# Products of constants in TensorE's waits, in the last stages of a two-layer perceiver

## The edit

A helper issues `count` matmuls of 512 columns, of the fp16 identity with a part of `kT`, both of which nobody writes any more, into a bank that holds nothing wanted then. It does so only where the room has several banks, that is for the second batch after the loop. It is called ahead of six kinds of waits of TensorE.

```diff
+def pe_keep_busy(pe, m, room, place, count):
+
+    if not room.shared and len(room.places) > 1:
+        for _ in range(count):
+            pe.matmul(room[place][:, 0:BLK], m.ident_fp16[:, :], m.kT[:, 0, 0:BLK], start=True, stop=True)
...
 def pe_dilated(pe, m, x, a, s, b, room, at):
     sem = s[f"dil_pe{b}"]
     yield at["xT"]
+    pe_keep_busy(pe, m, room, 5, 12)
     pe.wait_ge(s[f"ln_dve{b}"], NORM_STEPS * NORM["dilated"])
...
         yield at[f"t{n}"]
+        pe_keep_busy(pe, m, room, 7, 4)
         pe.wait_ge(s[f"dil_act{b}"], DIL_ACT[f"exp{n}"])
...
     yield at["aT"]
+    pe_keep_busy(pe, m, room, 6, 20)
     pe.wait_ge(s["mx_turned"], 16 * MX_SLICES)
     pe.wait_ge(s[f"ff_dve{b}"], BLOCKS["back"])
...
         yield at[f"mT{h}"]
+        pe_keep_busy(pe, m, room, 6, 9 if h else 22)
         pe.wait_ge(s[f"ff_half{h}{b}"], BLOCKS["back"])
...
     yield at["down"]
+    pe_keep_busy(pe, m, room, 6, 2)
     pe.wait_ge(s[f"ff_act{b}"], FF_ACT["mT1"])
```

## What the kernel has to compute

```python
x = x + L0_xattn(ln(x), ctx); x = x + L0_attn(ln(x)); x = x + L0_ffn(ln(x))
x = x + L1_xattn(ln(x), ctx)      # 16 heads of 16, 4096 keys, quantized
x = x + L1_attn(ln(x))            # dilated: segments of 64, stride 2
    # g = each head's 32 own tokens of a segment
    # softmax(g g^T / 4) g, put back at their places
x = x + L1_ffn(ln(x))             # w_*: 1024 x 256, 1024 x 256, 256 x 1024
    # gate = q_act(x) @ q_w(w_gate).T; up = q_act(x) @ q_w(w_up).T
    # out = q_act(silu(gate) * up) @ q_w(w_down).T
    # q_act: per block of 32, a shared power of two, values rounded to a small float
```

## Where the time went without the edit

| | before |
|---|---|
| median of 3 executions | 736.98 us (735.31 to 737.95) |
| the profiled execution | 736.12 us |
| its span in the profile | 734.8 us |
| TensorE (PE) busy | 657.4 us, 89% |
| VectorE (DVE) busy | 572.5 us, 78% |
| ScalarE (ACT) busy | 372.1 us, 51% |
| mean granted TensorE clock | 0.967 |
| last softmax product of the attention loop (L1575) ends | 699.5 us |
| one tanh of 512 columns (ACT L1985) | 0.60 us |
| one product of 512 columns on VectorE (DVE L1907, L1914) | 0.69 us |

### Profiler output for the unedited kernel

The page is one execution under the profiler, slowest core; times in us unless marked ns, Lnnn a source line. Parts: engine busy times, 40 slices in busy tenths (PEclk is TensorE's granted clock), DMA queues, the critical chain, the costliest instruction groups (busy, mean ns, idle before and its releaser), DMA issues. The chain is left out here.

```text
span 734.8 us, 13080 instructions
## 1 busy us (share of the span) xinstructions
PE 657.4 (89%) x4834; PEld 416.9 (57%) x4834; DVE 572.5 (78%) x1045; ACT 372.1 (51%) x584; POOL 298.5 (41%) x399
## 2 busy tenths in 40 slices
PE   4899999999999979999999998968998998788843
PEld 3456676666666756766776665744553444334421
DVE  3698976977786777688898656577989999999655
ACT  4544334333433434344443424418868998787811
POOL 3185534463455431666663134425324332223100
PEclk9999999999999999999999999998999999999965
DMA  9366787756655657998767738737989999789900
GB/s 296 109 140 134 161 172 161 166 127 139 127 140 129 148 145 208 181 208 185 148 162 148 172 82 178 146 117 159 179 128 165 176 197 188 143 141 162 181 0 8
DMA packets 347152, 111.22 MB, mean 151 GB/s; under 512 B 313544, under 2 KB 344528, under 8 KB 346832
## 3 DMA queue, kind: packets, MB, share of 16 engines
q1 hardware_dynamic: 347088, 110.39, 72.0%
HBM read 32.23 MB, written 0.26 MB: 44 GB/s over the span
## 5 line engine op out<-in xcount | busy, mean ns | idle before, releaser
L871 PE MATMUL psum<-c_nat,eT 128*128 128x256 f16 x1536 | 189.2, 274 | 0.7 <-ACT u_sb L1002 0.7
L845 PE MATMUL psum<-cT,qk 128*128 128x512 f16 x768 | 171.0, 379 | 1.2 <-ACT cT L765 1.1
L1621 ACT ACTIVATE cT<-psum,bias,q_scale 128x1024 f16<-128x1024 f32 x128 | 153.4, 1202 | 35.8 <-PE psum L1534 22.4
L871 PEld LDWEIGHTS psum<-c_nat,eT 128*128 128x128 f16 x1536 | 150.8, 98 | 27.0 <-issue 1.2
L1550 DVE TENSOR_REDUCE tops<-psum 128x1 f32<-128x512 f32 x256 | 158.4, 679 | 9.4 <-PE psum L1534 9.2
L1534 PE MATMUL psum<-kT,v_space 128*128 128x512 f16 x512 | 142.0, 386 | 18.8 <-DVE tops L1550 12.5
L845 PEld LDWEIGHTS psum<-cT,qk 128*128 128x128 f16 x768 | 74.9, 98 | 86.1 <-ACT cT L765 1.3
L1039 DVE TENSOR_REDUCE neg_max<-psum 128x1 f32<-128x2048 f32 x32 | 73.2, 2288 | 34.5 <-PE psum L845 34.3
L1534 PEld LDWEIGHTS psum<-kT,v_space 128*128 128x128 f16 x512 | 45.3, 98 | 86.6 <-DVE tops L1550 53.8
L1027 DVE TENSOR_TENSOR e_lo<-e_all,e_hi 128x2048 f16<-128x2048 f32 x32 | 84.2, 2631 | 0.0
L708 ACT ACTIVATE qT<-psum 128x128 f32<-128x128 f32 x32 | 8.9, 278 | 130.6 <-PE psum L690 130.4
(11 more groups left out here) (232 smaller groups left out, 849.4 us busy)
## 6 DMA issues: line engine op xcount, KB each, us to landing
wq_h<-in_L_xattn_Wq SPq DMA_DIRECT2D x32, 128.0 KB, 2.4
wk_h<-in_wkT SPq DMA_DIRECT2D x32, 128.0 KB, 2.4
wv_h<-in_L_xattn_Wv SPq DMA_DIRECT2D x32, 128.0 KB, 2.4
wo_h<-in_L_xattn_Wo SPq DMA_DIRECT2D x32, 128.0 KB, 2.5
mx_land<-in_mx_weights SPq DMA_DIRECT2D x8, 384.0 KB, 3.8
v_space<-in_ctx SPq DMA_DIRECT2D x4, 512.0 KB, 7.8
cT<-in_ctx SPq DMA_DIRECT2D x2, 1024.0 KB, 10.5
c_nat<-in_expert_wT SPq DMA_DIRECT2D x2, 1024.0 KB, 7.1
```

What stands on the lines that cost most here:

```text
L845: ins = pe.matmul(s_ps[:, n * 512:(n + 1) * 512], c.qk[:, u % 2, q_part, k, :], m.cT[:, b, c_part, 4 * n:4 * n + 4, k, :], start=(k, q_par ...
L871: ins = pe.matmul(u_ps, c.eT[:, v % 2, e_part, j, :], m.c_nat[:, v // H0, c_part, j, :], start=(j, e_part, c_part) == (0, 0, 0), stop=(j, ...
L1621: act.activation(x.y[:, u % 2, q * CHUNK:(q + 1) * CHUNK], m.bank(3 + 2 * (q % 2), 2), ACT.Exp, bias=m.bias[:, u:u + 1], scale=m.q_scale[: ...
```

## On the chip

About level: a run takes 0.36% less time than it did.

The changed kernel takes 733.04 us (median of 20 executions, 730.25 to 735.76); the kernel before took 736.08 us over 20 executions (733.04 to 739.78). The ratio is 0.9964, with a 95% interval of 0.9947 to 0.998: faster by 0.36%, or 2.6 us of 736.08, the interval being 1.5 to 3.9 us. The two medians lie 3.0 us apart.

A forecast was written before the change was run, and what follows sets the result against it. It took one serial chain through TensorE, VectorE and ScalarE, at TensorE's low clock, to bound the stretch behind the last attention products. Gains of 0.8 + 0.8 + 0.3, less about 0.2, gave 737.0 - 1.7 = 735.3 us, between 733.6 and 737.4.

The forecast's parts named there:

- The gain of the feed-forward stage: Feed-forward stage: 0.8 from gate and up products, 0.8 from the last product, 0.3 from small transposes, 1.9 us gained.
- Gate and up products: Feed-forward stage: fall from 3.60 to about 1.8 us, but tanh and two VectorE passes end last, leaving 0.8 us.
- Last product: End of the feed-forward stage: falls from 1.89 to about 1.1 us, a gain of 0.8 us.
- Small transposes: Feed-forward stage: the small transposes give 0.3 us.
- The twelve fills overrun their wait: Dilated stage: wait is 3.00 us; if the clock rises after about 4 us of fills, they end some 1.6 us late.
- take half: Dilated stage, behind the twelve fills: fp32 products, 3.3 us of chain at the low clock, then take half.
- The dilated stage comes out near zero: Dilated stage: late fills and faster fp32 products nearly cancel, from -0.5 to +1.1; about 0.2 us lost in the sum.
- begin at the low level: Dilated stage: the first twelve fills start at the low clock, about 0.45 us each, so they do not fit their wait.
- The twenty fit into their 5.12 us: Ahead of the transposes of a_q: twenty fills fit into the 5.12 us wait if the clock is still high.
- the forecast's way to slower: Clock falls ahead of the twenty: 2.1 us late from the twelve, about 1 to 2 from the twenty, 0.9 gained; 739.2 us.
- 737.0 - 1.7 = 735.3 us: Whole kernel: 737.0 us before, 1.9 gained in the feed-forward stage, about 0.2 lost before it, giving 735.3 us.
- the stated range: Whole kernel's time: between 733.6 and 737.4 us around the forecast 735.3 us.

## Review

### Why the prediction had the mechanism and missed the time

The main cause of the measured outcome: the wide fills in the feed-forward stage hold TensorE's granted clock at 1.00 (2.4 GHz) in its two large products, where it was 0.50 (1.2 GHz), and the products, which stand in a serial chain, get shorter. From the transposes of `a_q` to the end took 16.83 to 16.87 us in four profiles without wide fills there and 14.93 to 14.96 us in four with them: 1.9 us. The same number of fills with 16 columns in place of 512 left the clock of both products at 0.50 and the time at a ratio of 1.0009 (0.9984 to 1.0033).

- **The gain of the feed-forward stage, forecast 1.9 us: right, also in its terms.** Gate and up products: forecast from 3.60 to about 1.8 us, of which 0.8 reaches the end, because tanh and two passes of VectorE then end last; measured 1.90 us, and VectorE's start on the second half of the gate 0.85 earlier, of which about 0.1 is the shorter transposes of `a_q`. Last product: forecast 0.8, measured 0.84. Small transposes: forecast 0.3, measured about 0.3 in both places together.
- **The twelve fills overrun their wait by some 1.6 us: right.** The transposes of `mine` start 5.99 us after the last softmax products begin in the kernel before, and 7.53 and 7.17 us after in two profiles of the change: 1.5 and 1.2 us late.
- **The fp32 products behind the twelve "take half" of 3.3 us: too much.** The chain from the transposes of `mine` to the first scores took 3.26 us before and 2.07 after, so 1.19 us came back and not 1.65.
- **The dilated stage comes out near zero, with 0.2 us lost: right for the profiles taken.** From the last softmax products to the transposes of `a_q` it took 19.40 and 19.02 us in two profiles of the change, and 19.04 and 18.81 in two of the kernel before. Its fills alone left the time at a ratio of 0.9995 (0.9973 to 1.0018). But the step that the fills "begin at the low level" is one case of two: where the clock had not yet fallen, the same part took 18.28 us (with the fills of the dilated stage alone) and 17.95 us (with seven fills in place of the twelve).
- **The twenty fit into their 5.12 us if the clock is still high: right.** 0.81 us of idle was left. Without the dilated fills they began low, took 6.12 us and overran by 0.6 us; that was the twenty's part in the forecast's way to slower, and in the trace it cost less than the 1 to 2 us given for it, because the clock rose 3.3 us after they began. With them alone the kernel still took 734.03 us against 735.91.
- **The step that failed is the first term of the sum "737.0 - 1.7 = 735.3 us": the 737.0.** It is the median of three executions, 736.98 us. Over 20 executions the same kernel has 736.08 us, and single ones go from 733.04 to 739.78. With it the sum is 736.08 - 1.7 = 734.4 us, and the stated range, moved by the same 0.9 us to 732.7 to 736.5, holds the measured 733.04. The range allowed for the doubt in the other terms and hardly for this one, which is as large as any of them.
- **The larger part of the miss, from 734.4 to 733.04 us, isn't settled.** By the ratio the gain is 2.6 us, and the 1.7 of the sum lies within its interval of 1.5 to 3.9. The four timings with the wide feed-forward fills gave ratios of 0.9959 to 0.9974, or 1.9 to 3.0 us of 736; the traces show 1.9 us in the feed-forward stage. Of the rest the runs show this much. The profile of the change was one with much low clock: its mean granted clock is 0.981, and the median of the 20 executions is 0.984; in the kernel before, the profile and the median of 31 later executions both have 0.967. By an estimate from these, 0.003 of 732 us is 4.4 us at 1.00 in place of 0.50. The time goes with it: the eight executions of the change with a mean clock of 0.986 or more have spans of 728.9 to 731.8 us, the four with 0.981 or less 731.9 to 734.4. So the typical execution of the change stood at the high clock for longer than the profile that was read. Where it did, in the dilated stage or in the loop ahead, no trace shows, nor whether the fills cause it; chance isn't excluded either. The loop ahead alone ended up to 5 us apart in eight profiles (696.11 to 701.12 us), whichever fills the kernel had.

### What to carry to other kernels

Where a serial chain through several engines lets TensorE idle, look at the granted clock of that stretch, not at the mean of the whole kernel (0.967 here). The gain of holding it up is the TensorE time on the chain at the low clock less that at the high one, cut by what other engines end last in its place: 3.60 to 1.90 us of products gave only 0.75 here. Fills of 512 columns did it and fills of 16 did not; nothing between was tried. They have to be there in every long wait (raising the clock once was lost in the next 5 us of idle), and should be short enough for their wait at the low clock too: twelve in a wait of 3.0 us ended 1.2 to 1.5 us late. A gain of 2 us in a kernel whose executions spread over 7 us is better read from fixed marks in the traces, and a forecast of its absolute time needs a range for the baseline's own doubt.

### What the runs showed of the hardware

The moment at which the granted clock changes isn't fixed to the program. Twelve fills took 4.92, 4.44 and 4.52 us in three profiles, and seven took 1.67 us in a fourth, where the clock was still high; the attention's output product, ahead of every fill, took 1.22 or 0.70 us in different profiles, the two of the unchanged kernel among them. The Trainium skill says under "TensorE: Matmul & The Clock Gate", Part 1, that the number of slow matmuls at a kernel's start differs from run to run of the same kernel. These stages lie at a kernel's end, and there the traces show the same of the rise, with the numbers above, and of the fall.

The clock also fell where TensorE had not stood still for long. In the kernel before it fell at about 712.9 us, 0.1 us behind the product with the values (711.55 to 712.83), with no idle above 1.02 us since it had risen at 709.5. With fours of fills in those waits it stayed up at this place in both profiles of the whole change, and in the one of the dilated fills alone, which had nothing behind that product.

The granted clock is not what TensorE does at the moment. With the dilated fills alone it fell at about 702.9 us while the twelve were running, and was 0.50 from 703.0 to 705.5 with TensorE busy all the time. With the narrow fills it was 1.00 from 720.5 to 723.5, behind the gate and up products, with TensorE idle all the time, and 0.50 again for the last product. It rose there too in two other profiles without wide fills in the feed-forward stage, from 723.5 and from 724.0 us on; their time from the transposes of `a_q` to the end was the same to 0.04 us, since hardly any of a large product ran while it was up.

The narrow fills also give the price of the instructions: 73 matmuls of 16 columns in the waits changed neither the part up to the transposes of `a_q` (19.04 us with and without them) nor the part behind (16.85 against 16.84).
